# Self-attention value product with whole f32 scores stationary and 33 value columns moving

**Profiler page.** How to read it: one execution, slowest core, us unless ns; L and a number is a source line. 1 busy time by engine, 2 the same in 40 slices (tenths; PEclk the granted TensorE clock), 3 DMA queues, 4 the chain that set the end, 5 groups by cost and what they waited for, 6 DMA issues and landing times.

```text
span 455.3 us, 5225 instructions; the slowest of 8 cores (441.6 to 455.3 us)
## 1 busy us (share of the span) xinstructions
PE 392.0 (86%) x1808; PEld 323.1 (71%) x1808; DVE 287.5 (63%) x473; ACT 230.9 (51%) x386; POOL 170.6 (37%) x146
## 2 busy tenths in 40 slices
PE   1388698787799799999999999797799999999964
PEld 1266587676678688888878888676588888887742
DVE  4640654699716955444467788748467767765795
ACT  3420245987862632333230753548487887874240
POOL 4420043768924156222223267901113213232242
PEclk9789799988899999999999999888788888888876
DMA  7465778782300232333331046798803444000002
GB/s 173 133 94 185 152 193 253 204 218 94 92 3 23 92 94 93 96 107 100 102 109 44 19 119 141 183 219 220 202 12 100 104 105 105 1 0 1 0 1 92
DMA packets 29865, 48.69 MB, mean 107 GB/s; under 512 B 7680, under 2 KB 7809, under 8 KB 29840
## 3 DMA queue, kind: packets, MB, share of 16 engines
q1 hardware_dynamic: 29840, 48.37, 40.1%
HBM read 35.25 MB, written 11.54 MB: 103 GB/s over the span
## 4 chain that ended last, share of the span: by engine, by line
PE 44%; DVE 15%; SPq 11%; DMA 10%; issue 7%; ACT 6%; POOL 5%; POOLq 0%; DVEq 0%; ACTq 0%
PE psum L1356 9%; PE psum L1357 8%; PE psum L1358 8%; PE psum L1591 5%; DMA attention_q_k<-q_l 4%; SPq L608 3%; PE psum L1605 3%; PE psum L1606 3%; POOL head_rms L742 2%; SPq L557 2%; PE psum L1471 2%; DMA k_halves<-keys_turned_l 2%; DMA k_halves<-context_keys_turned_l 2%; DMA bias_rows<-in_L_attn_qkv_b 2%; ACT pT_h L895 1%
## 5 line engine op out<-in xcount | busy, mean ns | idle before, releaser
L1282 DVE TENSOR_REDUCE negative_max<-psum 128x1 f32<-128x1024 f32 x32 | 38.8, 1215 | 15.7 <-PE psum L1584 15.6
L711 POOL TENSOR_TENSOR pT_l<-pT,pT_h 128x512 fp32r<-128x512 f32 (+1 forms) x32 | 38.8, 1232 | 25.0 <-ACT pT_h L895 25.0
L769 POOL TENSOR_TENSOR prT_l<-prT_whole,prT_h 128x512 fp32r<-128x512 f32 x16 | 20.5, 1279 | 72.8 <-ACT prT_whole L987 72.8
L982 ACT ACTIVATE prT_h<-psum 128x512 fp32r<-128x512 f32 x64 | 37.2, 599 | 20.0 <-PE psum L1591 18.5
L1591 PE MATMUL psum<-identity,probabilities 128*128 128x128 f32 x256 | 44.8, 307 | 2.8 <-ACTq L972 2.8
L1591 PEld LDWEIGHTS psum<-identity,probabilities 128*128 128x128 f32 x256 | 36.1, 156 | 12.8 <-DVE ffn_h_l L1275 3.2
L729 POOL TENSOR_TENSOR gelu_l<-gelu,gelu_h 128x512 fp32r<-128x512 f32 x16 | 21.6, 1350 | 58.4 <-DVE gelu_h L1201 58.4
L1287 DVE TENSOR_TENSOR prT_l<-psum,prT_h 128x512 fp32r<-128x512 f32 x48 | 31.5, 685 | 12.4 <-ACT prT_h L982 12.4
L968 ACT ACTIVATE probabilities<-psum,negative_max 128x1024 f32<-128x1024 f32 x32 | 35.7, 1116 | 6.6 <-DVE negative_max L1282 6.6
L928 ACT ACTIVATE gelu<-psum,mlp_b 128x512 f32<-128x512 f32 x16 | 11.0, 690 | 51.9 <-PE psum L1358 51.9
L1018 DVE TENSOR_TENSOR w_l<-raw_weights,w_h 128x1024 fp32r<-128x1024 f32 x16 | 28.2, 1774 | 5.7 <-ACT w_h L798 5.7
(11 more groups left out here) (264 smaller groups left out, 1086.9 us busy)
## 6 DMA issues: line engine op xcount, KB each, us to landing
raw_weights<-in_L_attn_mlp_w SPq DMA_DIRECT2D x8, 1024.0 KB, 6.3
raw_weights<-in_L_attn_qkv_w SPq DMA_DIRECT2D x3, 1024.0 KB, 8.4
q_stack<-attention_q_k SPq DMA_DIRECT2D x12, 256.0 KB, 6.0
k_stack<-attention_q_k SPq DMA_DIRECT2D x12, 256.0 KB, 6.6
k_head<-k_halves SPq DMA_DIRECT2D x6, 512.0 KB
raw_weights<-in_L_xattn_W_kv SPq DMA_DIRECT2D x2, 1024.0 KB, 5.9
k_masked<-k_halves SPq DMA_DIRECT2D x6, 256.0 KB
q_head<-q_halves SPq DMA_DIRECT2D x6, 256.0 KB
```

The costliest lines, as they stand in the source:

```text
L711: pool.tensor_tensor(pT_l[:, m % 2, piece(j)], pT[:, m % 2, piece(j)], pT_h[:, m % 2, piece(j)].bitcast(F32), ALU.subtract).then_inc(pl_re ...
L982: act.activation(P_h[:, n % RING, :], bank_of(name), ACT.Copy).then_inc(prh_ready, 1)
L1282: dve.tensor_reduce(nmax[:, n:n + 1], bank[:, b:b + 2, :].rearrange("p a k -> p (a k)"), AX, ALU.min).then_inc(max_ready, 1)
```

**Timings so far.**

| | before |
|---|---|
| time, median of 3 runs | 452.44 us (451.41 to 460.38) |
| span of the profiled execution, slowest core | 455.3 us |
| PE busy | 392.0 us (86%) |
| DVE busy | 287.5 us (63%) |
| ACT busy | 230.9 us (51%) |
| POOL busy | 170.6 us (37%) |

**Task.**

```python
qkv = x @ qkv_w + qkv_b
q, k, v = jnp.split(qkv, 3, axis=-1)          # then to (b, H, l, D)
q_prime, k_prime = jax.nn.relu(q), jax.nn.relu(k)
q_cos, q_sin = (q_prime * cos_w, q_prime * sin_w)
k_cos, k_sin = (k_prime * cos_w, k_prime * sin_w)
kv_cos_cumsum = jnp.cumsum(jnp.einsum('bhld,bhle->bhlde', k_cos, v), axis=2)
context_cos = jnp.einsum('bhld,bhlde->bhle', q_cos, kv_cos_cumsum)
...
context = context_cos + context_sin
...
norm = jnp.einsum('bhld,bhld->bhl', q_cos, k_cos_cumsum) + jnp.einsum('bhld,bhld->bhl', q_sin, k_sin_cumsum)
output = context / (norm[..., None] + EPS)    # EPS = 1e-6
output = output.transpose(0, 2, 1, 3).reshape(b, l, e)
return output @ out_w + out_b
```

**Change tried.** The scores of a head stay whole f32 in one buffer of three heads. The value product now keeps a 128x128 block of scores (keys by queries) stationary and moves the head's 32 value columns and a column of ones, f32 as well: 10 matmuls a head for the causal blocks, each with another stationary block. Its result has the queries on the partitions, with the norm as column 33; four heads share two banks. VectorE divides a chunk out of the two banks, TensorE transposes the rows of the chunk, ScalarE writes the high part and VectorE the low part. The high and low parts of the scores and of the values, the three evictions per head and both transposes of norms are gone. The projections of the last keys and queries come three heads later, the context's transposes three or four; the splits of four weight halves beside the heads move from VectorE to ScalarE (high) and GpSimd (low), the context's from VectorE to ScalarE and GpSimd.

The core of the diff:

```diff
-    between = {0: [("k", 2)], 1: [("q", 2)], 3: [("k", 3)], 4: [("q", 3)],
-               6: [("cx", 0)], 7: [("cx", 1)], 8: [("cx", 2)], 9: [("cx", 3)]}
-    after = {}
-    for c in range(NC - 1):
-        after.setdefault(c * CH + CH + 3, []).append(("n", c))
-        after.setdefault(c * CH + CH + 4, []).append(("w", c))
+    between = {0: [("k", 2)], 1: [("q", 2)], 6: [("k", 3)], 7: [("q", 3)], 10: [("cx", 0), ("cx", 1)], 11: [("cx", 2)], 12: [("cx", 3)]}
+    after = {c * CH + CH: [("t", c)] for c in range(NC - 2)}
     order = []
     for h in range(H1):
         order.append(("s", h))
         order += between.get(h, [])
         if h >= 2:
             order.append(("o", h - 2))
-        order += after.get(h, [])
-    return order + [("o", H1 - 2), ("o", H1 - 1), ("w", NC - 2)]
+            order += after.get(h - 2, [])
+    return order + [("o", H1 - 2), ("t", NC - 2), ("o", H1 - 1)]
...
-        V_split = at("values_split", 120, [P, TT - len(WHOLE_TILES), VW], F32R)
-        V_whole = at("values_whole", 120 + 4 * VW * (TT - len(WHOLE_TILES)) / KB, [P, len(WHOLE_TILES), VW])
+        V = at("values", 120, [P, TT, H1, DV])
         XS = at("x_scaled", 141, [P, TT, E])
-        pT = at("pT", 141, [P, 2, SC])
-        pT_h, pT_l = at("pT_h", 148, [P, 2, SC], F32R), at("pT_l", 155, [P, 2, SC], F32R)
-        pT_w = at("pT_whole", 162, [P, WHOLE_RING, WC])
-        bias_rows = at("bias_rows", 155, [P, 2 * E])
-        o_top, o_low = at("o_top", 167, [P, 2, L]), at("o_low", 171, [P, 2, L])
-        o_norm, wide_norm = at("o_norm", 175, [P, 2, L]), at("wide_norm", 193, [P, TT, CH, D1])
-        c_f = at("c_f", 179, [P, L])
+        pT = at("pT", 141, [P, SCORE_RING, SC])
+        bias_rows = at("bias_rows", 157, [P, 2 * E])
+        C_rows = at("context_rows", 167, [P, 2, TT, P])
...
-        BESIDE_HEAD = {8: WOUT, 10: WOUT + 1, 12: WV2, 14: WV2 + 1}
+        BESIDE_HEAD = {9: WOUT, 10: WOUT + 1, 14: WV2, 15: WV2 + 1}
...
-            return None if u // 2 == CONTEXT // 2 else "P" if u in (WK, WK + 1) else "D" if u in BESIDE_HEAD.values() else "A"
+            return None if u // 2 == CONTEXT // 2 else "P" if u in (WK, WK + 1) else "A"
 
         def low_by(u):
-            return None if u // 2 == CONTEXT // 2 else "P" if u in (WK + 1, WV + 1) else "D"
+            return None if u // 2 == CONTEXT // 2 else "P" if u in (WK + 1, WV + 1) or u in BESIDE_HEAD.values() else "D"
...
+        def scores_of(m, k, t):
+
+            col = sum(L - n * P for n in range(k)) + (t - k) * P
+            return pT[:, m % SCORE_RING, col:col + P]
+
+        def o_bank(half):
+            return bank[:, 4 + half, :].rearrange("p (t x) -> p t x", t=2)[:, :, 0:CH * DV].rearrange("p t (h d) -> p t h d", d=DV)
+
+        def o_finished(m):
+
+            return filled(f"o{m // CH}.1") if m % CH == CH - 1 else (o_done, m - m // CH + 1)
...
             for what, m in A_ORDER:
-                if what == "s":
-                    for j in range(SPLIT):
-                        pool.wait_ge(ph_ready, m * SPLIT + j + 1)
-                        pool.tensor_tensor(pT_l[:, m % 2, piece(j)], pT[:, m % 2, piece(j)], pT_h[:, m % 2, piece(j)].bitcast(F32),
-                                           ALU.subtract).then_inc(pl_ready, 1)
-                    if m % CH == 2 and m > CH:
-                        add_parts(m // CH - 1)
-                    if m % CH == 1 and m > CH + 1:
-                        context_low(m // CH - 2)
-            context_low(NC - 2)
-            add_parts(NC - 1)
+                if what == "cx":
+                    context_low(m)
+                elif what == "s" and m in BESIDE_HEAD:
+                    weight_low(BESIDE_HEAD[m])
...
+            def context_high(c):
+                act.wait_ge(*filled(f"t{c}"))
+                act.activation(cT[0][:, c, :], bank_of(f"t{c}"), ACT.Copy).then_inc(ch_ready, 1)
 
             act.wait_ge(consts_loaded, 16 * 11)
             for what, m in A_ORDER:
                 if what in "kq":
                     relu_high(what, m)
-                elif what == "s":
-                    if m % CH == 0 and m > CH:
-                        widen(m // CH - 2)
-                    if m >= 2:
-                        act.wait_ge(*filled(f"o{m - 2}"))
-                    for j in range(SPLIT):
-                        act.wait_ge(*drained(f"s{m}.{j}"))
-                        act.activation(pT_h[:, m % 2, piece(j)], pT[:, m % 2, piece(j)], ACT.Copy).then_inc(ph_ready, 1)
-                elif what == "o":
-                    evacuate(m)
-                    if m == H1 - 2:
-                        widen(NC - 2)
+                elif what == "t":
+                    context_high(m)
                 elif what == "cx":
                     weigh("c", f"cx{m}", m)
-
-            widen(NC - 1)
+                elif what == "s" and m in BESIDE_HEAD:
+                    act.wait_ge(*filled("q3"))
+                    weight_high(BESIDE_HEAD[m])
+            context_high(NC - 1)
...
             def divide(c):
 
-                name = f"w{c}"
-                dve.wait_ge(*filled(name))
-                dve.wait_ge(sum_ready, c + 1)
-                dve.tensor_tensor(c_f[:, :], bank_of(name), c_f[:, :], ALU.mult).then_inc(free_sem(name), 1)
-                dve.wait_ge(*drained(name))
-                dve.tensor_copy(cT[0][:, c, :], c_f[:, :]).then_inc(ch_ready, 1)
+                for half in range(2):
+                    t, n = slice(2 * half, 2 * half + 2), 2 * c + half
+                    if c and half == 0:
+                        dve.wait_ge(rows_ready, n)
+                    dve.wait_ge(*filled(f"o{c}.{half}"))
+                    dve.tensor_scalar(norm[:, t, :], o_bank(half)[:, :, :, D1], 1e-6, None, ALU.add).then_inc(norm_ready, 1)
+                    dve.wait_ge(norm_ready, n + 1)
+                    dve.reciprocal(inv_norm[:, t, :], norm[:, t, :]).then_inc(inv_ready, 1)
+                    dve.wait_ge(inv_ready, n + 1)
+                    if c >= 2:
+                        dve.wait_ge(*filled(f"t{c - 2}"))
+                    dve.tensor_tensor(C_rows[:, c % 2, t, :].rearrange("p t (h d) -> p t h d", d=D1), o_bank(half)[:, :, :, 0:D1],
+                                      inv_norm[:, t, :].unsqueeze(3).to_broadcast([P, 2, CH, D1]), ALU.mult).then_inc(free[4 + half], 1)
+                    dve.wait_ge(*drained(f"o{c}.{half}"))
+                    dve.sem_inc(rows_ready, 1)
+
+            def context_low(c):
+                dve.wait_ge(ch_ready, c + 1)
+                dve.tensor_tensor(cT[1][:, c, :], bank_of(f"t{c}"), cT[0][:, c, :].bitcast(F32), ALU.subtract).then_inc(free_sem(f"t{c}"), 1)
+                dve.wait_ge(*drained(f"t{c}"))
+                dve.sem_inc(c_ready, 1)
 
             for what, m in one_head_later(A_ORDER):
...
                 elif what == "s":
                     for j, keys in enumerate(KEYS):
-                        s, col, to = f"s{m}.{j}", 0, STARTS[j]
+                        s = f"s{m}.{j}"
                         dve.wait_ge(*filled(s))
-                        scores = pT[:, m % 2] if j < SPLIT else pT_w[:, m % WHOLE_RING]
-                        if j < SPLIT and m >= 2:
-                            dve.wait_ge(pl_ready, (m - 2) * SPLIT + j + 1)
-                        elif j >= SPLIT and m >= WHOLE_RING:
-                            dve.wait_ge(*filled(f"o{m - WHOLE_RING}"))
+                        if j == 0 and m >= SCORE_RING:
+                            dve.wait_ge(*o_finished(m - SCORE_RING))
+                        to, col = STARTS[j], 0
                         for size in [L - k * P for k in keys]:
-                            ins = dve.tensor_tensor(scores[:, to:to + size], bank_of(s)[:, col:col + size], table[:, 0:size], ALU.mult)
+                            ins = dve.tensor_tensor(pT[:, m % SCORE_RING, to:to + size], bank_of(s)[:, col:col + size], table[:, 0:size], ALU.mult)
                             to, col = to + size, col + size
                         ins.then_inc(free_sem(s), 1)
-                    if m % CH == 1 and m > CH + 1:
-                        divide(m // CH - 2)
-                    if m in BESIDE_HEAD:
-                        u = BESIDE_HEAD[m]
-                        dve.wait_ge(*loaded(u))
-                        dve.wait_ge(*filled("q3"))
-                        dve.tensor_copy(unit(u)[1], unit(u)[0]).then_inc(high_done["D"], 1)
-                        weight_low(u)
-                elif what == "cx":
-                    weighed_low("c", m)
-                elif what == "n":
-                    invert_norm(m)
-
-            c = NC - 1
-            divide(c - 1)
-            invert_norm(c)
-            divide(c)
-            dve.wait_ge(ch_ready, NC)
-            dve.tensor_tensor(cT[1][:, c, :], c_f[:, :], cT[0][:, c, :].bitcast(F32), ALU.subtract).then_inc(c_ready, 1)
+                elif what == "o" and m % CH == CH - 1:
+                    divide(m // CH)
```

(195 more changed lines are left out.)

1 line of the change is left out of this document (removed).

**Predicted.** The prediction took a ring of hand-overs to bound the later attention stage, TensorE after the change: 54 us of work plus 3 us of waits make about 57 instead of 71, so 452.4 - 14 = 438 us, range 430 to 449.

**After the run.** The kernel now needs 5.6% more time.

The kernel became slower: 477.62 us, median of 4 runs (476.92 to 479.54), against 454.13 us for the kernel before beside it. The ratio is 1.056 (95% interval 1.051 to 1.061). Any kernel here also has a slower state, with a lower granted clock on some cores of a die, and ratios leave it out on both sides, so they are not always the quotient of the two medians.

What follows compares the result with a forecast made beforehand.

Steps and rivals of the forecast that it cites:

- That TensorE would become the limit of the stage, and that its waits for the other engines would go: Attention stage: TensorE limits it instead of the hand-over ring, 3 us of waits remain, 71 falls to about 57 us.
- The price of a pair: Value product, 20 load and multiply pairs: 1.1 to 2.1 us per head, likely 1.6, so 16 heads cost 2.6 us more.
- Low clock taken as something to win back: Attention stage: about 4.5 us of TensorE's 57.6 busy us, put down to the low clock, is subtracted.
- The rest of the sum: TensorE in the attention stage: 57.6 less 4.5, less 1.6 of norm transposes, plus 2.6, is 54 us; 3 us waits.
- The forecast's strongest way to the other side: Value product: loads not hidden, 0.19 us a pair, 3.8 us per head, about 476 us; slower by over 2%: 0.07.
- The clock theory: Follow-up forecasts, attention stage: narrow products make the granted clock fall to 0.50 for 50 us; wide ones keep it near 1.00.
- the pairs: Follow-up rival, value product: the number of load and multiply pairs costs; with 132 columns 475 us or more; no chance given.

**Why the prediction was wrong.**

The main cause of the slowdown is TensorE's clock. The new value product loads a 128x128 block of scores for each 33 columns of values that it moves (the 32 of a head and one of ones), and in this stream the granted clock falls from 1.00 to 0.50 (2.4 to 1.2 GHz) with TensorE busy 100% of the time. The kernel took 477.6 us (ratio 1.056 to the kernel before), and its attention stage, from the first score product to the out-projection, 94.7 us at a mean clock of 0.64. With 132 columns moving past the same loads and the rest of the work as it was, the clock in the stage was 0.98, the stage took 68.8 us and the kernel 444.3 us (ratio 0.985). The difference of 0.071 is some 32 us, and 25.9 us of it lie in the stage. The rest is less well placed: by the two profiles 5.3 us lie behind the stage, where the first passes still ran at the low clock, and 2.5 us ahead of it, where the clock was no lower (0.97 against 0.87). The forecast was 438 us, range 430 to 449. Of the 37.7 us by which the stage missed its forecast of 57 us, 25.9 go with the clock and 11.8 are there with 132 columns too.

- **That TensorE would become the limit of the stage, and that its waits for the other engines would go: right.** Its idle time in the stage fell from 13.4 to 2.1 us, while ScalarE's work there fell from 52.2 to 13.8 us and GpSimd's from 46.6 to 14.4 us.
- **The price of a pair: mis-sized.** The new product of a head is 20 pairs of load and multiply. The forecast bounded it by 1.1 to 2.1 us, from f32 transposes at 0.10 us each, and put 1.6 into the sum, which made 2.6 us more for 16 heads than the old product at 1.44 us. A head took 2.20 us at full clock, 0.110 us a pair, a little above the upper bound, so the term is 16 x (2.20 - 1.44) = 12.2 us. Halving the transposes' price for the narrower stream was the error: the pair costs the same with 33, 66 and 132 columns (2.20, 2.20 and 2.22 us a head), since the load sets its pace. By the Trainium skill, TensorE: Matmul & The Clock Gate, section "LDWEIGHTS (loading the stationary operand)", a load takes P / 1.2 ns with P its columns, whatever its rows, which makes an estimate of 107 ns for 128 columns. The 110 ns a pair here agree with that at full clock, and the 212 ns a pair at half clock do not.
- **Low clock taken as something to win back: the step that failed.** The forecast subtracted 4.5 us for the low clock of the kernel before, as something that would go. There it stands behind waits (0.50 from 108.6 to 111.6 us, behind 3.0 us without work). The forecast priced the new stream at full clock throughout, without a reason. Instead the mean clock of the stage went from 0.93 to 0.64, and it fell where no wait stood before it. A value product took 4.1 to 4.2 us in each of the last nine heads, the scores between them 1.22 us instead of 0.67, and the first passes of the out-projection ran at the low clock too.
- **The rest of the sum: close, once the clock is held.** With 132 columns TensorE was busy 63.5 us in the stage. The forecast's 54 us of work with 2.20 us per head in place of 1.6 is 54 + 16 x 0.60 = 63.6. That they agree to 0.1 us is in part luck: the forecast took off 1.6 us for the transposes of norms and inverses, which took 2.6 us (six groups of 0.36 to 0.55 us), it put the new transposes of the context's rows at nothing (three groups of 0.35 to 0.44 us), and some 3 us of the measured stage still ran at the low clock, behind a wait. Waits were 5.3 us rather than 3: 3.3 on the loads of the stacked keys and 2.1 on a bank that VectorE had to free. So even with the clock held the change is worth 1.5% of the kernel and not 3%, as the 12.2 us that the products cost more take up most of what shorter waits and the low clock of before gave back.
- **The forecast's strongest way to the other side named the right time for another reason, which was luck.** It gave 476 us for pairs of 0.19 us, each with a load that is not hidden. Pairs did take 0.21 us in the last nine heads, but by the halved clock; at full clock they took 0.11.

The clock theory was tested against the pairs from two more sides. With the scores and values rounded to fp32r, 10 pairs a head instead of 20 and as narrow, the kernel took 447.4 us (0.993) and the clock still fell to 0.50, on one core with its last wait more than 8 us back: fewer pairs shorten the stage, and do not keep the clock. With one dense 512-column pass before each piece of scores, 48 passes of useless work, the narrow products ran at a mean clock of 0.96 until the last heads and the kernel took 456.5 us (1.014). With 66 columns the clock held on three of the eight cores and fell to 0.50 to 0.64 on the other five. So the clock follows the columns that move in the stream, and not the number of loads; why it does stays open.

The profile's busy time does not foretell the clock in this case: PE was busy 50.1 of 50.1 us from 101.0 to 151.1 us at a clock of 0.50. With 132 columns it was busy for less of the stage (63.5 of 68.8 us, against 92.6 of 94.7) and had the higher clock, past the same loads. The Trainium skill, TensorE: Matmul & The Clock Gate, section "What's actually happening", says that a hardware block "sets K/N based on how busy the PE has been recently", K/N being the share of clock pulses that it lets through. If so, the busy time of a profile is not the measure that it goes by here.

**What to carry to other kernels.**

Before making the side with many columns stationary, price a head as pairs times the load's time, here 0.11 us per 128x128 block with anything from 33 to 132 columns moving past it, and then ask what the clock will be: a timeline with no gaps is no proof that TensorE keeps 2.4 GHz. If the stream is long and narrow, look at PEclk by window first, and widen the moving side within the load's shadow (here 132 columns cost what 33 did) or put dense work between the narrow products. Removing work from three other engines was worth at most the 13.4 us that TensorE had waited for them, and each microsecond added to TensorE came off that.

**What the runs showed of the hardware that was not expected.**

- The clock fell in the middle of a stream without an idle gap. On the slowest core value products took 2.20 us each at first, 3.70 us at 76.0 us, 2.15 to 2.20 us again behind each of two projections of 512-column passes, and 4.1 to 4.2 us from 101 us on, and the clock then stayed at 0.50 until the dense passes of the out-projection, which begin at 151 us.
- The way back differed by core: on three cores (1, 5 and 6) the clock returned to 1.00 in the product that follows eight transposes with 128 columns moving, stayed up for two or three products of 2.2 to 2.3 us, and fell again. These cores ended first (458.6 to 464.9 us, the others 467.5 to 475.0).
- With 66 columns moving three cores of a chip kept a clock of 1.00 from 100 to 125 us and five had 0.50 to 0.64, in one execution of one program. In the same window all eight had 0.50 to 0.74 with 33 columns, and 1.00 with 132.
- Added work with no result, 48 dense passes, brought the kernel from ratio 1.056 to 1.014, with the clock of the narrow products at 0.96 until the last heads.
- A pair of load and multiply took 0.110 us with f32 and 0.109 us with fp32r, at 33 to 132 columns; f32 costs here by having two pairs for one.
